# Eight groups of unread 512-column products on TensorE in a four-layer graph and mixture-of-experts kernel, with a new issue order

**Profiler page.** The page is one execution under the profiler, slowest core; times in us unless marked ns, Lnnn a source line. Parts: engine busy times, 40 slices in busy tenths (PEclk is TensorE's granted clock), DMA queues, the critical chain, the costliest instruction groups (busy, mean ns, idle before and its releaser), DMA issues.

```text
span 496.4 us, 8530 instructions; the slowest of 8 cores (486.0 to 496.4 us)
## 1 busy us (share of the span) xinstructions
PE 431.8 (87%) x1987; PEld 339.4 (68%) x1987; DVE 351.5 (71%) x881; ACT 317.9 (64%) x645; POOL 188.1 (38%) x188
## 2 busy tenths in 40 slices
PE   2756989999999987789779978999999998699897
PEld 2445757676778866687648747788888876466685
DVE  2876889888668755666845653788896886678674
ACT  1444767776677565667657635568775675388884
POOL 2433355555323311300430431257375565332543
PEclk9965899999999997789977985999999999599999
DMA  7930310021100180000110000522144110020601
GB/s 209 337 125 2 87 42 24 0 63 47 43 2 0 36 297 9 0 2 2 40 46 1 1 2 0 188 61 75 49 146 148 65 45 1 1 65 3 170 23 42
DMA packets 10833, 31.01 MB, mean 62 GB/s; under 512 B 1249, under 2 KB 1377, under 8 KB 9122
## 3 DMA queue, kind: packets, MB, share of 16 engines
q1 hardware_dynamic: 10786, 30.47, 19.7%
HBM read 29.81 MB, written 0.66 MB: 61 GB/s over the span
## 4 chain that ended last, share of the span: by engine, by line
PE 60%; DVE 15%; issue 9%; ACT 7%; DMA 5%; POOL 2%; DVEq 1%; SPq 0%; ACTq 0%; POOLq 0%
PE group_psum L922 7%; PE group_psum L1149 7%; PE group_psum L1150 6%; PE group_psum L1151 6%; PE group_psum L924 6%; PE group_psum L923 6%; PE group_psum L1376 3%; DVE group_work L1076 3%; PE group_psum L1396 2%; PE group_psum L550 2%; DMA x_all<-in_x 2%; PE group_psum L1382 2%; PE group_psum L704 1%; PE group_psum L1751 1%; PE group_psum L1830 1%
## 5 line engine op out<-in xcount | busy, mean ns | idle before, releaser
L1106 POOL TENSOR_TENSOR group_hid_low<-group_work,group_hid_high 128x512 fp32r<-128x512 f32 x88 | 120.5, 1375 | 197.8 <-ACT group_hid_high L1089 197.5
L1089 ACT ACTIVATE group_hid_high<-group_work 128x512 fp32r<-128x512 f32 x176 | 106.3, 626 | 28.5 <-DVE group_work L1076 21.4
L1039 ACT ACTIVATE group_psum<-group_psum,constants 128x512 f32<-128x512 f32 x80 | 52.0, 654 | 31.2 <-PE group_psum L924 30.7
L922 PE MATMUL group_psum<-tokens_high,big_high 128*128 128x512 f32 x128 | 55.8, 436 | 3.8 <-DVE group_work L1073 1.9
L1149 PE MATMUL group_psum<-group_hid_high,big_high 128*128 128x512 f32 x128 | 52.4, 409 | 1.4 <-DVE group_hid_low L1104 1.0
L924 PE MATMUL group_psum<-tokens_high,big_low 128*128 128x512 f32 x128 | 51.8, 405 | 0.0
L923 PE MATMUL group_psum<-tokens_low,big_high 128*128 128x512 f32 x128 | 51.6, 403 | 0.0
L1150 PE MATMUL group_psum<-group_hid_low,big_high 128*128 128x512 f32 x128 | 50.4, 394 | 0.0
L1151 PE MATMUL group_psum<-group_hid_high,big_low 128*128 128x512 f32 x128 | 50.3, 393 | 0.0
L1104 DVE SCALAR_TENSOR_TENSOR group_hid_low<-group_work,group_hid_high 128x512 fp32r<-128x512 f32 x56 | 41.8, 751 | 1.1 <-ACT group_hid_high L1089 1.0
L1076 DVE TENSOR_TENSOR group_work<-group_psum,small_high 128x512 f32<-128x512 f32 x40 | 27.5, 688 | 16.6 <-ACT group_psum L1039 8.3
(11 more groups left out here) (289 smaller groups left out, 1003.8 us busy)
## 6 DMA issues: line engine op xcount, KB each, us to landing
big_raw<-in_experts SPq DMA_DIRECT2D x8, 1024.0 KB, 12.0
small_raw<-group_rows SPq DMA_DIRECT2D x27, 256.0 KB, 3.5
small_high<-group_rows SPq DMA_DIRECT2D x27, 256.0 KB, 3.3
mid_raw<-in_lstm SPq DMA_DIRECT2D x2, 1024.0 KB, 21.9
mid_raw<-in_experts SPq DMA_DIRECT2D x2, 1024.0 KB, 6.1
small_raw<-in_experts SPq DMA_DIRECT2D x1, 1024.0 KB, 4.9
constants<-in_constants SPq DMA_DIRECT2D x1, 972.5 KB, 7.7
x_all<-in_x SPq DMA_DIRECT2D x2, 256.0 KB, 5.6
```

Source lines behind the costliest of these rows:

```text
L922: pe.matmul(bank, w.high[:, mix.first(k)], high_x, start=True, stop=False)
L1039: act.activation(mix.raw_hidden(k), mix.product(k), mix.layer.act, bias=mix.bias(k)).then_inc(mix.hid_ready, 1)
L1089: act.activation(mix.halves(k)[0], mix.hidden(k), ACT.Relu if mix.rectified[k] else ACT.Copy).then_inc(mix.high_ready, 1)
L1106: return engine.tensor_tensor(low, mix.hidden(k), high.bitcast(F32), ALU.subtract)
```

**Timings so far.**

- median of 3 runs: 497.5 us (496.42 to 535.68)
- profiled execution: 497.92 us
- its span, slowest core (3): 496.4 us
- spans of the 8 cores: 486.0 to 496.4 us
- PE busy: 431.8 us, 87% of the span
- VectorE, ScalarE, GpSimd busy: 351.5, 317.9, 188.1 us
- chain that ended last: PE 60%, DVE 15%, issue 9%, ACT 7%, DMA 5%

**Reference program.**

```python
x = x + _L0_gnn_ref(_layernorm(x), adj, ...)   # masked softmax attention over the nodes
x = x + _L0_ffn_ref(_layernorm(x), ...)        # 8 experts, hidden 512, top 2, relu
x = x + _L1_gnn_ref(_layernorm(x), adj, ...)   # two graph convolutions, then LSTMs over windows of 1 to 4
x = x + _L1_ffn_ref(_layernorm(x), ...)        # 8 experts, hidden 128, top 2, gelu
x = x + _L2_gnn_ref(_layernorm(x), adj, ...)   # attention over 256 edges
x = x + _L2_ffn_ref(_layernorm(x), ...)        # 16 experts, hidden 256, top 2, relu, then a layer norm
x = x + _L3_gnn_ref(_layernorm(x), adj, ...)   # three hop matrices
x = x + _L3_ffn_ref(_layernorm(x), ...)        # 8 experts, hidden 256, top 2, gelu
```

**Change tried.** A new stage, `Warm`, issues on TensorE a wait and then a number of products of the identity matrix with one of its columns repeated 512 times, each into the same bank; nothing reads them. Eight are made: one of 32 products ahead of the first layer's attention of group 1; one of 6 behind the first layer's mixture of group 1; 7 and 4 behind the LSTMs of group 0 and 1; 14 and 7 behind the second layer's mixtures; 2 and 3 behind the third layer's. Each has to be issued before the first tick of the stage that next uses the bank. Their ticks are spread singly through `TURNS`, which is a new string throughout. The order of waits and the work of all other stages stay as they were.

```diff
+    def all_needs(self, t):
+        return self.needs(t) + (self.warmed if t == 0 else [])
+    warmed = []
...
+class Warm(Stage):
+    def __init__(self, chip, bank, free, last, before=()):
+        self.chip, self.bank, self.free, self.last, self.before = chip, bank, free, last, list(before)
+        self.ticks = 1 + PRODUCTS[count_of(chip, "warms", 1)]
+    def needs(self, t):
+        return self.before if t == 0 else []
+    def pe(self, pe, t):
+        chip = self.chip
+        if t == 0:
+            pe.wait_ge(*self.free)
+            return
+        pe.matmul(self.bank, chip.ident_r[:, :], chip.ident_r[:, 0:1].to_broadcast([P, COLS]), start=True, stop=True)
...
+PRODUCTS = (32, 6, 7, 4, 14, 7, 2, 3)
...
-TURNS = ("@@A]ABA]]]AA]AA_^^AA_ABA]_^AAB]A]A]A^AA^]A^A]ABA]A]A[A[APAAP_A^^AAA^N^ABQNA^PNOPB^QMPLNMBMKLKBLJPMJM"
...
+TURNS = ("]]_AA{=_=A=AA{A==AAB==__`_A_`AA`B=A==A=_A==A=_A====BA==`==`_===A=A===A_=A=__=B=A`AA^`A^`AABAPA`A_NPA"
...
-        before = stage.needs(t) + (row.after if row.at == 0 else [])
+        before = stage.all_needs(t) + (row.after if row.at == 0 else [])
...
+        warms = [Warm(chip, chip.sides[1].psum[:, 0:COLS], (setup.identities, 1), attentions[1], [(setup, 1)]),
+                 Warm(chip, chip.down[1][:, :], mixtures[1].done, lstms[1][1], [(mixtures[1].tail, mixtures[1].tail.ticks - 1)])]
+        for g in range(GROUPS):
+            lstm = lstms[g][-1]
+            warms.append(Warm(chip, chip.down[g][:, :], lstm.done, mixtures[GROUPS + g].down, [(lstm, lstm.ticks - 1)]))
+        for n in range(1, 3):
+            for former, mixture in zip(mixtures[n * GROUPS:(n + 1) * GROUPS], mixtures[(n + 1) * GROUPS:]):
+                warms.append(Warm(chip, mixture.bank[:, :], former.done, mixture.down,
+                                  [(former.tail, former.tail.ticks - 1)]))
+        for warm in warms:
+            warm.last.warmed = [(warm, warm.ticks - 1)]
```

More of the change, by code:

```diff
@@ L1996, in ticks_of @@
 def ticks_of(*stages):
     return [(stage, t) for stage in stages for t in range(stage.ticks)]
-LETTERS = "ABCDEFGHIJKLMNOPQRSTUVWXYZabcdefghijklmnopqrstuvwxyz0123456789!#$%&()*+,-./:;<=>?@[]^_`{|}~"
-TURNS = ("@@A]ABA]]]AA]AA_^^AA_ABA]_^AAB]A]A]A^AA^]A^A]ABA]A]A[A[APAAP_A^^AAA^N^ABQNA^PNOPB^QMPLNMBMKLKBLJPMJM"
[L2005 to L2019, removed]
@@ new lines @@
+LETTERS = "ABCDEFGHIJKLMNOPQRSTUVWXYZabcdefghijklmnopqrstuvwxyz0123456789!#$%&()*+,-./:;<=>?@[]^_`{|}~'"
+PRODUCTS = (32, 6, 7, 4, 14, 7, 2, 3)
+TURNS = ("]]_AA{=_=A=AA{A==AAB==__`_A_`AA`B=A==A=_A==A=_A====BA==`==`_===A=A===A_=A=__=B=A`AA^`A^`AABAPA`A_NPA"
+         "A`{NA`BPNPANO`BMMLLPKBQMQLKPNMJBJMPL|KMPLBNLM`J|QKKPJJKQMQMPLLNP`KMKJL{LJMPKNKJPJLBMLPJMKNLPM`MPBLJB"
+         "KLNP^MJKBPNJMPLKQ`KJ|^BMJMPBLNKP|LBQKJMLQBPBLMBJNMKJBPPKJLLKBNKJJMLKPMPBKBMJNLBPLJ`MMKL{PKNBJJBYKBLP"
+         "KMBBPMYLB|WJNWPM|LYBWKYBLPKYBJZZXJNWMKMLLYJVKJJKWVJVUTUVSUTIUIVYTVZITSYUCVUTTWSUSYVSCTYSVCUWUSYVTCVZ"
+         "YT{WCSYU|SUZCVTU|TYCSWSVCYVCTYU|VUWZCYSVYWTCUUSVTVCSYUCTUYCVTWSTVUCTUSTYCCCTVSYYW{USZCCVZVCUSCYTTCCU"
+         "SWYCCVVYSWSUTSCUVYTCCY{VCWSCU{YVUCUCTYTWSCVSCVTUTYCYSTUTCWVSSVCCCSUTSUTCSCCCRRRCD>C>DCC?DCDCCDCDDCC|"
+         "DDC>@@C>CDDCCD|>|CDCDC~DCCD=CCDC>>D=DDDCC~DCDCDD=C==DCD=D=C=DDhCDCCCDDfhDCDDDfhCfDDCChfD|DDhgDhD|DeD"
+         "gDedDfdDg@cD{DeDcdgeDbDdDgcDfhbDDehDdcgDecbfDdgD~DeDbgcDfebdcD>bDbdc>DbaDDaDa>ED=E==D=E=>EDD=DD==pD="
+         "EEDEnp=>EDDEDEonpEnpmoEl~mopkEmlnpo~mnEjopkEE~ljmEon~klmlEjnEkpkolEmknjljEkjom~ljEkEEji=EiEEEi=>>FEF"
+         "EFF>EFEE[F>EE>>>E>==E~FEEEFFxEEEFExFEFvE~xvEFvw~yxFxuv=tuxwFtysvrFsrututuyFsyuxuFrtsxFFvrtstrxuFsx@u"
+         "FtFvFssxFturrrxFsF~ytu's~F'vtusxFy~yxFtvrurFyutxxrs[r~FFFvuuxsttuFxstryFsxyFvyutFryrxsustFvxrsFutxrv"
+         "FrFsr6Ftut4xuxt6Fv4uuF6xFtsrtFu64sx4s{6t'5vs3y7rr77322u1x536420x1733sr3u71sr26y~036702xtvt102u437y66"
+         "ux21}t4103~216t0360221s433r0v6x21612324rusut03x6rts12rv0su61tsr3r407sr032s61602131r7472610'13q2q3261"
+         "006qq17q436234q0103q21664203072q6363410q2670132G604G3=2210376G112G362041326G01107G64033211G0'0G{2G10"
+         "0'z'GGGzzGzzzzGG=GzGz>G>H=GHHG(GHG(HHGG'GHHH&H%%((%H%$()(H#%)$H)>&)%#H$!>!$$9H#$9((#H!H%!$%#H##H)9'H"
+         "9(!$H;9%/H#!!;/9$(H;H(!%9H;#:9$/./#!-.%;,<-$(;<:./.)+/<%(.,.-$#+;,9!%(;$-/.-,++</!-,;%,.+/);-$#./.(<"
+         ",%9;-/+-$!-,<;.(/++#-.#-;<9!%/,;/+.9,!.9-;#,+-$,/;,++,+.!9/.#9+--!,,9+8+88***",)
@@ L2071, in program @@
         ends = [(setup, 0), (setup, 0)]
-        mixtures, routings, lstms = [], [], []
+        mixtures, routings, lstms, attentions = [], [], [], []
         for layer in LAYERS:
@@ L2077, in program @@
                     stages = [Attention(side, norm)]
+                    attentions.append(stages[-1])
                 elif layer.n == 1:
@@ L2081, in program @@
                         stages.append(Lstm(side, g, p, lstm_split, stages[-1].done))
-                    lstms.append(stages[-1])
+                    lstms.append(stages[1:])
                     stages.append(AddHidden(side, g, stages[-1].done))
@@ L2102, in program @@
                       [(mixture.down_ready, mixture.units + mixture.K) for mixture in (first, second)]),
-                 Load(splits[3], ins["experts3"], [(lstm, lstm.ticks - 1) for lstm in lstms],
-                      [lstm.done for lstm in lstms])]
-        order = placed(chains + parts + [Row(f"load{n}", [load]) for n, load in enumerate(loads, 1)] + [
+                 Load(splits[3], ins["experts3"], [(steps[-1], steps[-1].ticks - 1) for steps in lstms],
+                      [steps[-1].done for steps in lstms])]
+        warms = [Warm(chip, chip.sides[1].psum[:, 0:COLS], (setup.identities, 1), attentions[1], [(setup, 1)]),
[9 more added lines that the diff above has]
+            warm.last.warmed = [(warm, warm.ticks - 1)]
+        order = placed(chains + parts + [Row(f"warm{n}", warms[n::2]) for n in range(2)] + [Row(f"load{n}", [load]) for n, load in enumerate(loads, 1)] + [
             Row("setup", [setup]), Row("layer_one", [layer_one]),
@@ L2112, in program @@
             Row("split2", [splits[2]], [(mixture.down, mixture.K - 1) for mixture in (first, second)]),
-            Row("split3", [splits[3]], [(lstm, lstm.ticks - 1) for lstm in lstms])])
+            Row("split3", [splits[3]], [(steps[-1], steps[-1].ticks - 1) for steps in lstms])])
         with nc.Block() as block:
```

**After the run.** The edit saved 4.1% of the run time.

| | before | after |
|---|---|---|
| median | 496.96 us (495.98 to 535.68, 4 runs) | 474.48 us (474.35 to 477.53, 4 runs) |
| ratio | | 0.9592, 95% interval 0.9505 to 0.9678 |
| profiled execution, its span | 497.92 us, 496.4 us | 477.53 us, 475.9 us |

What follows compares the result with a forecast made beforehand. TensorE was taken to bound most of the span, the change acting in its idle gaps: 14 us of clock won back less 3 us of delay, order nothing, net 11 us, so 497.5 - 11 = 486.5 us, between 477 and 497.

Steps and rivals of the forecast that it cites:

- the new issue order: The replaced `TURNS` string, over the whole kernel: counted as nothing, 0 us in the sum.
- the products keep the clock up: In TensorE's gaps behind norms, softmaxes and top-2: unread products keep it busy, so following work starts at full clock; 14 us.
- 14 - 3 = 11 us net: Whole kernel: 14 us from clock won back, less 3 us of delay by the 75 products on the chain.
- 20 us of the slowest core's lost clock: Half of the slowest core's 41 us of lost clock was to come back, worth 20 x 0.7 = 14 us.
- the 0.7 us of time for each us of clock: From two cores with the same program: 15 us of lost clock cost about 10 us of time.
- The 3 us of delay: On the chain: 75 products, 17 us at 0.23 us each, mostly in idle time, delay real work by 3 us.
- the groups stand where the low stretches are: At the layer ends and in the first attention: the eight groups of products stand where the clock is low.
- 2 and 3 products are few for the low stretch near 400 us: Behind the third layer's mixtures: 2 and 3 products are few for the 10 us of low clock at 424 us.
- routing gaps get none: In routing: TensorE has gaps there that get no unread products; one reason to count only half the loss.
- The rival, that the products cost more than they bring: Clock falls anyway; fillers cost 75 x 0.43 = 32 us, a third delaying the chain: 508 us; over 2% slower had chance 0.06.

**Why the prediction came out at half the gain.**

The main cause, and the step that failed. The prediction counted the new issue order as nothing. With all unread products and their waits left out, the new order alone takes 485.12 us, 12.3 us less than the kernel before (ratio 0.975, interval 0.9695 to 0.9804). That is the larger part of the 22.5 us, and more than the whole forecast. With the products already in, the order is worth more still: the old order with the same 75 products takes 495.08 us, the new one 474.48. The range could not hold it, since nothing in the sum stood for it. The change's description named the order, the diff showed the string replaced from its first letter to its last, and the page had TensorE idle for 13% of the span: that was the place to ask what else the order could move.

Where the order pays. Its lead is won for the most part in the first layer and then kept: with only the first 335 of 1,594 ticks in the new order, up to the end of the first mixture, and no products, the kernel took 489.3 us against 498.3 us, 9.0 us of the 12.3 (by the ratios to the kernel before, 0.9841 and 0.975, 8 of 12); with only the first 78 ticks, up to the end of the first routing, 495.05 us, 3.2 us. Most of these 3.2 us can be read in the VectorE timeline of the first routing (start, us, line, operation). The kernel before, core 0:

```profile
40.74 0.19 DVE L741 TENSOR_TENSOR group_logits<-group_psum,constants 128x32 f32<-128x32 f32 x1 [1.41 <-PE group_psum L704]
...
41.52 0.17 DVE L780 TENSOR_TENSOR group_shifted<-group_top 128x8 f32<-128x8 f32 x1
41.62 0.69 DVE L443 TENSOR_TENSOR big_low<-big_raw,big_high 128x512 fp32r<-128x512 f32 x1
...
43.64 0.18 DVE L796 RECIPROCAL group_inverse<-group_total 128x4 f32<-128x4 f32 x1
43.93 1.10 DVE L798 TENSOR_TENSOR group_pair<-group_pair,group_inverse 128x8 f32<-128x8 f32 x1
45.13 1.00 DVE L809 TENSOR_TENSOR group_hot<-group_hot,group_pair 128x64 f32<-128x64 f32 x1
46.23 0.23 DVE L814 TENSOR_TENSOR group_work<-group_hot 128x64 f32<-128x64 f32 x1
```

and what GpSimd did beside it:

```profile
43.74 1.26 POOL L443 TENSOR_TENSOR big_low<-big_raw,big_high 128x512 fp32r<-128x512 f32 x1 [2.76 <-ACT big_high L434]
44.96 1.09 POOL L541 TENSOR_TENSOR x_all<-x_all,constants 128x512 f32<-128x512 f32 x1
```

The same steps with the new order alone, core 0, VectorE and then GpSimd (lines are 5 higher there):

```profile
40.23 0.19 DVE L746 TENSOR_TENSOR group_logits<-group_psum,constants 128x32 f32<-128x32 f32 x1 [0.42 <-PE group_psum L709]
...
42.50 0.18 DVE L801 RECIPROCAL group_inverse<-group_total 128x4 f32<-128x4 f32 x1
42.79 0.17 DVE L803 TENSOR_TENSOR group_pair<-group_pair,group_inverse 128x8 f32<-128x8 f32 x1
43.06 0.23 DVE L814 TENSOR_TENSOR group_hot<-group_hot,group_pair 128x64 f32<-128x64 f32 x1
43.39 0.23 DVE L819 TENSOR_TENSOR group_work<-group_hot 128x64 f32<-128x64 f32 x1
43.53 0.69 DVE L448 TENSOR_TENSOR big_low<-big_raw,big_high 128x512 fp32r<-128x512 f32 x1
```

```profile
43.80 1.57 POOL L448 TENSOR_TENSOR big_low<-big_raw,big_high 128x512 fp32r<-128x512 f32 x1 [3.45 <-ACT big_high L439]
45.33 1.14 POOL L546 TENSOR_TENSOR x_all<-x_all,constants 128x512 f32<-128x512 f32 x1
```

Two things stood in the old order's routing, and each is read from a start and an end. A 128x512 split of weights, 0.69 us, sat inside the routing's short VectorE steps. And an 8-element step took 1.10 us and a 64-element one 1.00 us, where the new order has 0.17 and 0.23: the first ended at 45.03 us, when GpSimd's step ended at 45.00, the second at 46.13, when the next ended at 46.05. Both engines read two operands from SBUF there. With the 0.5 us by which the first VectorE step of the routing starts earlier (40.74 and 40.23 us), the last short step ends at 46.46 us before and at 43.62 us with the new order, 2.8 us apart. The Trainium skill, page "SBUF — State Buffer", section "SBUF: two separate sides", has VectorE with two SBUF inputs and a GpSimd step that reads SBUF share one pair of ports, held for a whole instruction; these four ends agree with it.

With only the first 78 ticks moved, core 0 has the two steps at 42.80 us (0.17 us long) and 43.08 us (0.23 us) and the last one ending at 43.62 us, as with the whole new order. And TensorE waits for that last step. Its waits from 40 to 60 us on core 0 (in total, times, longest), before and with the 78 ticks:

```profile
PE group_psum L711 <- DVE group_work L814: 3.3, 1, 3.3
```

```profile
PE group_psum L711 <- DVE group_work L814: 0.2, 1, 0.2
```

No run moved the split alone or the GpSimd steps alone, so how the 2.8 us divide between them is read from the timeline and not tested.

The other 6 us of the first layer are located by the run with 335 ticks, but not to one wait. Behind the first routing TensorE's busy time shows them as denser work: from 55 to 105 us, at a full clock in both, it was busy for 46.53 us before and for 48.63 us in the new order, and from 35 to 55 us for 15.1 us (47 products) and 16.6 us (67 products, at a granted clock of 0.80 instead of 0.58; core 0 of each). One place is the same pairing of VectorE and GpSimd once more, in the kernel before, core 0:

```profile
61.69 1.72 DVE L443 TENSOR_TENSOR big_low<-big_raw,big_high 128x512 fp32r<-128x512 f32 x1
```

```profile
61.58 1.29 POOL L1106 TENSOR_TENSOR group_hid_low<-group_work,group_hid_high 128x512 fp32r<-128x512 f32 x1 [1.64 <-ACT group_hid_high L1089]
```

TensorE then waited 1.7 us for the VectorE step behind this split. From 25 to 105 us the seven splits of this kind on VectorE took 0.93 us each before and 0.69 us with the new order alone, 1.7 us in all on this core. How much of the 6 us that is, and which ticks did the rest, was not tried.

That the products keep the clock up: right, and it is their columns. With the products cut from 512 to 32 columns, all waits kept, the time was 485.76 us, that of the order alone. With all of them the clock lost (1 minus the granted clock, times the length, as the mean of the cores) fell from 27.7 to 11.4 us. TensorE had idle time in a norm at the layer's end, and what followed ran at 1.2 GHz; the chain of core 1 from 235 to 249 us shows the difference. New order alone:

```profile
240.93 1.86 PE group_psum L709 x8
...
246.58 2.05 PE group_psum L1835 x8
```

and with all products:

```profile
235.15 2.15 PE group_psum L2016 x5
237.30 0.94 PE group_psum L709 x8
...
242.25 1.13 PE group_psum L1835 x8
```

Five products at 0.43 us stand on the chain, 2.15 us, and the steps behind them run at 2.4 GHz, in 0.94 and 1.13 us instead of 1.86 and 2.05. So the clock had fallen here in spite of them, and what they did was to run through the low stretch, for the most part while TensorE had to wait for ScalarE anyway (1.4 us, from 239.51 to 240.93 us, without them). From the ScalarE step that ends the norm to the end of the L1835 products it is 10.9 us without the products and 10.0 us with them, 0.9 us won at this place. On this core the whole stretch from 240 to 250 us had a granted clock of 0.50 without the products and of 1.00 with them. The Trainium skill, page "TensorE: Matmul & The Clock Gate", section "What's actually happening", has the array at half rate when idle and at full rate when kept busy; the traces agree, with 0.43 and 0.23 us for a 512-column product.

The size of the products' part: forecast 14 - 3 = 11 us net, measured 10.6 us on top of the new order by the medians and 8 us by the ratios to the kernel before. The pieces: 20 us of the slowest core's lost clock were to come back; the mean core got 16.3 back, of which the 0.7 us of time for each us of clock, taken from two cores of the kernel before, makes 11.4 us. The 3 us of delay was an estimate that no run measured by itself. So the net size was nearly right, but in part by luck, as the factor is no constant. With the same products in the old order the mean core got 12.6 us of clock back (31.5 to 18.9), where 0.7 gives 9 us, and the time fell by 2.4 us (495.08 us, ratio 0.9953, interval 0.9909 to 0.9997). There TensorE waited 1.1 us in a product's own wait, and six of them took 1.79 us on the chain of one core. Clock won in time that the chain does not spend on TensorE, or won by products that stand in front of the chain, is no time won. That is an argument from these two places; how much of the missing 6.6 us is either was not tried.

That the groups stand where the low stretches are: half right. The first and largest group brought little: with it alone in the new order the kernel took 484.32 us, 0.8 us less than without it, though the lost clock from 25 to 60 us fell from 7.9 to 4.8 us. So the price of the low clock in that stretch was overrated. The likely reason, read and not tested: much of its chain runs on the other engines and on DMA (one load of routing rows, small_raw from group_rows, is 14.7% of core 0's chain from 28 to 62 us with the new order alone). By difference, the gain of the products comes from the other 43: at the start of the last hop addition the full change leads the order alone by 7.5 us, of which 1.8 were there at the end of the LSTMs and 5.2 at the end of the edges. That 2 and 3 products are few for the low stretch near 400 us was right: 4.9 of 5.6 us of lost clock are still there. That routing gaps get none was right too: the page still has 0.7 from 36 to 48 us.

The rival, that the products cost more than they bring (508 us), did not come about: they run at 0.43 us in places, but all 75 together brought time in the new order, and 2.4 us even in the old one.

**What to carry to other kernels.**

A diff that adds one thing and also replaces the issue order is two changes: give each a term of its own, and look for ticks of other work, splits of weights above all, that stand among the short dependent steps of a chain, on VectorE and on GpSimd beside it. Unread products can pay where a chain leaves TensorE idle and then comes back with TensorE work of its own (here 8 to 10.6 us for 75 of them, but 0.8 us for the 32 in the first attention alone); at 32 columns they brought nothing, and with places made for another order 2.4 us. A granted clock is not time: the same products won back 16.3 us of clock for 8 to 10.6 us of time in one order, and 12.6 us of clock for 2.4 us in the other.

**What the runs showed of the hardware.**

A VectorE step of 8 elements takes 0.17 us alone and 1.10 us when a 128x512 step of GpSimd has begun 0.19 us before it, ending with that step to 0.03 us; a 64-element one took 1.00 instead of 0.23 us, and a 128x512 split that began 0.11 us behind such a step took 1.72 instead of 0.69 us. Products of 32 columns in the places of products of 512 left the clock where it was without any (28.3 against 27.7 us lost). And the low stretches move with the work: with the new order alone the clock lost from 290 to 320 us fell from 5.5 to 0.2 us, while that from 240 to 290 us rose from 5.2 to 9.6 us.
